# Attention queries projected already transposed, their parts sent over DRAM to the rows of each pair of heads

## What was changed

The projection has the weights `wq` as its stationary operand and the transposed norm as its moving one, so the queries come out with their features on partitions. ScalarE adds the bias (now one value per partition) and the scale while it evicts, and casts the high part; GpSimd subtracts the low part. SyncE stores each part to DRAM and reads it back by pairs of heads into `qT`: the high part twice, the low part once. The 96 rows of a pair are now three blocks of 32 (both heads' high, high, low), and the keys' split (`khl`) and the mask that puts each head's rows apart (`m32`) follow that order. The sixteen transposes, their four evictions and the two bias additions on VectorE are gone, and the scores wait once a unit for all its loads. In layer 1 SyncE issues these transfers between the early loads of expert weights.

```diff
+QIN = 16 * PARTS
...
+        qd = nc.dram_tensor("queries", (2, 2 * P, UN), F32).ap()
...
+            def queries_in(L, u):
+                U = NU * L + u
+                sp.wait_ge(s["q_high"], U + 1)
+                if U >= 3:
+                    sp.wait_ge(s["st_mm"], ME * (U - 2))
+                for part in range(2):
+                    if part == 1:
+                        sp.wait_ge(s["q_low"], U + 1)
+                    sp.dma_start(qd[part].rearrange("(a p) n -> p a n", a=2), qhl[:, part]).then_inc(s["q_out"], 16)
+                    sp.wait_ge(s["q_out"], 16 * (2 * U + part + 1))
+                    for row in ((0, TC), (2 * TC,))[part]:
+                        sp.dma_start(qT[row:row + TC, U % 3].bitcast(F32), qd[part].rearrange("(j r) n -> r j n", j=NS)
+                                     ).then_inc(s["qT_in"], 16)
+
+            for u in range(NU):
+                queries_in(0, u)
             sp.wait_ge(s["cnt_mm"], 1)
             ffn(0)
...
-            for e in range(EARLY[1]):
-                sp.wait_ge(s["gathered"], 64 * (e + 1))
-                experts(1, e, e + 1)
+            for u in range(NU):
+                if u < EARLY[1]:
+                    sp.wait_ge(s["gathered"], 64 * (u + 1))
+                    experts(1, u, u + 1)
+                queries_in(1, u)
             ffn(1)
...
-                def q_low(u, x):
-                    gp.wait_ge(s["q_high"], NT * L + UT * u + x + 1)
-                    g.tensor_tensor(qhl[:, x, :, 2, :].bitcast(F32R), qf[:, x].rearrange("p (h d) -> p h d", h=H),
-                                    qhl[:, x, :, 0, :], ALU.subtract).then_inc(s["q_low"], 1)
+                def q_low(u):
+                    gp.wait_ge(s["q_high"], NU * L + u + 1)
+                    g.tensor_tensor(qhl[:, 1].bitcast(F32R), qf, qhl[:, 0], ALU.subtract).then_inc(s["q_low"], 1)
...
-                    for k in range(KC):
-                        m = t.matmul(bD[:, 0:D], xnT[:, k, x * P:(x + 1) * P], wq[:, k, :], start=k == 0, stop=k == KC - 1)
+                def queries(u):
+                    U = NU * L + u
+                    pe.wait_ge(s["xnT_cp"], U + 1)
+                    turn_free()
+                    for a in range(2):
+                        for k in range(KC):
+                            m = t.matmul(bT[:, a * UN:(a + 1) * UN], wq[:, k, a * P:(a + 1) * P], xnT[:, k, :],
+                                         start=k == 0, stop=k == KC - 1)
                     m.then_inc(s["q_mm"], 1)
-                    out_read_by("q_biased", T + 1)
-
-                def q_turned(u, x, half):
-                    T = NT * L + UT * u + x
-                    pe.wait_ge(s["q_low"], T + 1)
-                    turn_free()
-                    for a in range(4):
-                        h = HP * (4 * half + a)
-                        m = transpose(bT[0:PK, a * P:(a + 1) * P], qhl[:, x, h:h + HP].rearrange("p h r d -> p (h r d)"))
-                    m.then_inc(s["qT_mm"], 1)
-                    turned_by("qT_cp", 2 * T + half + 1)
+                    turned_by("qf_in", 2 * U + 2)
...
                 def scores(u, i):
...
-                    if j % 4 == 0:
-                        pe.wait_ge(s["qT_cp"], 2 * T + j // 4 + 1)
+                    U = NU * L + u
+                    if i == 0:
+                        pe.wait_ge(s["qT_in"], QIN * (U + 1))
...
                     on(a, scores, 4)
-                    on(n, queries, 0)
                     on(p, weigh, 1)
                     on(a, scores, 5)
-                    on(r, norm2_turned)
-                    on(n, queries, 1)
+                    on(n, queries)
                     on(a, scores, 6)
                     on(e, scores_turned, 0)
+                    on(r, norm2_turned)
                     on(a, scores, 7)
...
+                def q_full(u):
+                    U = NU * L + u
+                    ac.wait_ge(s["q_bias_scaled"], L + 1)
+                    ac.wait_ge(s["q_mm"], U + 1)
+                    if U > 0:
+                        ac.wait_ge(s["q_low"], U)
+                    for a_ in range(2):
+                        a.activation(qf[:, a_], bT[:, a_ * UN:(a_ + 1) * UN], ACT.Identity, bias=bq[:, a_:a_ + 1], scale=SCALE
+                                     ).then_inc(s["qf_in"], 1)
+
+                def q_high(u):
+                    U = NU * L + u
+                    ac.wait_ge(s["qf_in"], 2 * U + 2)
+                    if U > 0:
+                        ac.wait_ge(s["qT_in"], QIN * U)
+                    a.copy(qhl[:, 0].bitcast(F32R), qf).then_inc(s["q_high"], 1)
...
-                    on(n, q_high, 0)
                     on(p, sums_ln, 1)
                     on(p, sums_out, 1)
+                    on(n, q_full)
+                    on(n, q_high)
+                    on(e, exponent, 0)
                     on(r, x2T_out)
```

More of the change, by code:

```diff
@@ L85 @@
 PT = ME * 2 * UN
-QHL = UT * H * PARTS * DH
+QHL = 2 * 2 * UN
+QIN = 16 * PARTS
 SCRATCH = VX + VT + QHL + 2 * UN + 2 * UN + 2 * UT * D + UT * HP * C + UT * P + P + C
@@ L91 @@
 EARLY = [(SECOND - PT) // n for n in SW]
-PACK1 = 2 * KC * D + 4 * D
+PACK1 = 2 * KC * D + 3 * D + KC
 PACK = PACK1 + 2 * KC * D
-CONSTS = 24
+CONSTS = 26
 def program(nc, x, ctxt, pack0, pack1, w13, w2, gate, gbias, u1, u2, eidx, ewts, fbias, out):
@@ L134, in program @@
         probs = low.rearrange("p (m n) -> p m n", m=ME)
-        qhl = upper(QHL).rearrange("p (x h r d) -> p x h r d", x=UT, h=H, r=PARTS)
+        qhl = upper(QHL).rearrange("p (r a n) -> p r a n", r=2, a=2)
         recs = upper(2 * UN).rearrange("p (a n) -> p a n", a=2)
@@ L145, in program @@
         khl = low[:, 2 * NB * D:2 * NB * D + 2 * NB * H * PARTS * DH].rearrange(
-            "p (b t h r d) -> p b t h r d", b=NB, t=2, h=H, r=PARTS)
+            "p (b t j r m) -> p b t j r m", b=NB, t=2, j=NS, r=PARTS)
         vtail = low[:, PT - D:PT]
         fw = arena[:, ATT + KBLK + KZ:ATT + KBLK + KZ + 2 * max(FW)].rearrange("p (u n) -> p u n", u=2)
-        acts = qhl.rearrange("p x h r d -> p (x h r d)")
+        acts = qhl.rearrange("p r a n -> p (r a n)")
         hidT = sb("hidT", [P, 2, F1])
@@ L155, in program @@
         xn = hid[:, 0:UT * D].rearrange("p (x d) -> p x d", x=UT)
-        qf = hid[:, UT * D:2 * UT * D].rearrange("p (x d) -> p x d", x=UT)
+        qf = hid[:, UT * D:2 * UT * D].rearrange("p (a n) -> p a n", a=2)
         xnT = other[:, 0:KC * UN].rearrange("p (k n) -> p k n", k=KC)
@@ L165, in program @@
         wq, wo = (pack[:, PACK - (n + 1) * KC * D:PACK - n * KC * D].rearrange("p (k n) -> p k n", k=KC) for n in range(2))
-        bv, bq, bk, bo = (pack[:, PACK1 - (4 - n) * D:PACK1 - (3 - n) * D] for n in range(4))
-        m48 = sb("m48", [P, HP])
+        bv, bk, bo = (pack[:, 2 * KC * D + n * D:2 * KC * D + (n + 1) * D] for n in range(3))
+        bq = pack[:, PACK1 - KC:PACK1]
+        mine = sb("mine", [P, PARTS + 1, HP])
+        m32 = sb("m32", [P, HP])
         ident = sb("ident", [P, P])
@@ L253, in program @@
             q_bias_scaled bofb_in
-            stat1 var1 ln1 rstd1 nmr1 xn1 bo_added xnT_mm xnT_cp q_mm q_biased q_high q_low qT_mm qT_cp
+            stat1 var1 ln1 rstd1 nmr1 xn1 bo_added xnT_mm xnT_cp q_mm qf_in q_high q_low q_out qT_in
             score_mm masked maxed m_high m_low mT_mm m_cp st_mm exped pv_mm ln_s recs_in oT_in y_mm resid
@@ L425, in const @@
                 m.then_inc(s["consts"], 1)
-            for t, v in ((ident[:], 0.0), (zero, 0.0), (m48[:], 1.0), (ustrict[:], 1.0), (ones[:], 1.0),
+            for t, v in ((ident[:], 0.0), (zero, 0.0), (mine[:], 1.0), (ustrict[:], 1.0), (ones[:], 1.0),
                          (eps[:], EPS), (cum[:], 0.0), (cum1[:], 0.0),
@@ L445, in _ @@
             select(ustrict[:], ALU.is_gt, 0.0, 0, [[1, P]], -1)
-            select(m48[:], ALU.is_ge, 0.0, 0, [[-PARTS * DH, HP]], 1)
+            select(mine[:], ALU.is_ge, 0.0, 0, [[-TC, PARTS + 1], [-DH, HP]], 1)
             select(sel16[:], ALU.not_equal, 1.0, -PK, [[-1, H]], 1)
@@ L452, in _ @@
             gp.wait_ge(s["consts"], made[0])
-            select(m48[:], ALU.is_ge, 0.0, PARTS * DH - 1, [[PARTS * DH, HP]], -1)
+            select(mine[:], ALU.is_ge, 0.0, DH - 1, [[TC, PARTS + 1], [DH, HP]], -1)
             select(sel16[:], ALU.not_equal, 1.0, -PK - H, [[-1, H]], 1)
@@ L459, in _ @@
                                     by_half[:, a, 0].unsqueeze(2).broadcast_to((P, HP, DH))))
+            const(g.tensor_tensor(mine[:, 0:2], mine[:, 0:2], mine[:, 2:4], ALU.add))
+            gp.wait_ge(s["consts"], made[0])
+            const(g.tensor_tensor(m32[:], mine[:, 0], mine[:, 1], ALU.add))
             assert made[0] == CONSTS
@@ L498, in k_low @@
                         m = g.tensor_tensor(khl[0:rows, b, part, :, 1, :].bitcast(F32R),
-                                            kf[0:rows, b, part].rearrange("p (h d) -> p h d", h=H),
```

(76 more changed lines are left out.)

## What the kernel has to compute

```python
# x (2, 1024, 256), ctx_1024 (2, 154, 256), 16 heads of 16, float32
q = layernorm(x) @ Wq.T + bq          # scaled by 1/sqrt(16) in the kernel
k = ctx @ Wk.T + bk
v = ctx @ Wv.T + bv
scores = einsum('bhtd,bhcd->bhtc', q, k)      # layer 1: causal mask
x = x + softmax(scores) @ v -> (2, 1024, 256) @ Wo.T + bo
x = x + experts(layernorm(x))         # layer 0: 9 experts, top 2 of sigmoid gates
                                      # layer 1: 8 experts, given routes
```

## The kernel as it stood

| What | before |
|---|---|
| timed | 1018.77 us (1018.15 to 1019.6) |
| profiled execution, its time / its span | 1021.45 / 1019.8 us |
| TensorE busy, whole span | 873.7 us, 86% |
| VectorE / ScalarE / GpSimd busy | 355.5 / 366.4 / 196.7 us |
| TensorE busy in 90 to 105 us (layer 0's attention), granted clock | 14.82 of 15 us, 1.00 |
| TensorE busy in 720 to 740 us (layer 1's attention), granted clock | 15.36 of 20 us, 0.91 |
| transposes out of `arena`, 128 x 96 blocks and others (L597) | 384, 74.4 us busy |
| their evictions to `qT` (L1004) | 64, 582 ns each |

### Its profile

The page is one execution under the profiler, slowest core; times in us unless marked ns, Lnnn a source line. Parts: engine busy times, 40 slices in busy tenths (PEclk is TensorE's granted clock), DMA queues, the critical chain, the costliest instruction groups (busy, mean ns, idle before and its releaser), DMA issues. The chain is left out here.

```text
span 1019.8 us, 18723 instructions
## 1 busy us (share of the span) xinstructions
PE 873.7 (86%) x6606; PEld 732.7 (72%) x6607; DVE 355.5 (35%) x1022; ACT 366.4 (36%) x748; POOL 196.7 (19%) x270
## 2 busy tenths in 40 slices
PE   6689999973999999999999645997898699999970
PEld 3366777643999999999999333765575489999960
DVE  5366677423312111211211427676655100000003
ACT  2467777631221212212112142675574422121210
POOL 3121142222000000000000623233341000000015
PEclk9589999975999999999999755898998989999995
DMA  8400010106566566566554212201110354745414
GB/s 299 168 1 2 2 37 27 43 26 227 204 242 221 204 226 235 205 222 233 214 207 195 78 56 82 101 21 43 42 38 7 155 209 164 238 165 199 163 61 123
DMA packets 33757, 137.24 MB, mean 135 GB/s; under 512 B 5952, under 2 KB 17344, under 8 KB 24096
## 3 DMA queue, kind: packets, MB, share of 16 engines
q1 hardware_dynamic: 26064, 115.57, 31.8%
q0 software_dynamic: 7632, 20.85, 6.0%
HBM read 117.52 MB, written 18.87 MB: 134 GB/s over the span
## 5 line engine op out<-in xcount | busy, mean ns | idle before, releaser
L912 PE MATMUL bank<-xtT,arena 128*128 128x128 f32 x2496 | 292.5, 277 | 0.0
L912 PEld LDWEIGHTS bank<-xtT,arena 128*128 128x128 f32 x2496 | 287.5, 194 | 0.1
L921 PE MATMUL bank<-arena,hidT 128*128 (+1 forms) x848 | 193.7, 379 | 1.4 <-DVE xy L1540 1.4
L921 PEld LDWEIGHTS bank<-arena,hidT 128*128 128x128 f32 x848 | 156.3, 190 | 20.8 <-issue 2.2
L569 POOL DMA_DIRECT2D ffn<-xy x63 | 34.2, 542 | 510.0 <-DVE xy L1540 510.0
L703 PE MATMUL bank<-fast 96*128 96x308 f32 x256 | 95.4, 388 | 33.9 <-DVE nmax L1338 32.7
L1338 DVE TENSOR_REDUCE nmax<-bank 128x2 f32<-128x308 f32 x224 | 102.5, 471 | 62.2 <-PE bank L703 61.0
L1540 DVE COPY xy<-bank 128x256 f32<-128x256 f32 x63 | 26.8, 425 | 234.5 <-PE bank L921 234.5
L1020 ACT ACTIVATE arena<-bank 128x512 f32<-128x512 f32 x160 | 90.4, 598 | 11.9 <-PE bank L735 6.7
L703 PEld LDWEIGHTS bank<-fast 96*128 96x128 f32 x256 | 51.7, 207 | 57.7 <-DVE nmax L1338 38.9
L597 PE MATMUL bank<-ident,arena 128*96 128x128 f32 (+2 forms) x384 | 74.4, 309 | 16.4 <-ACT fast L1004 5.3
(11 more groups left out here) (177 smaller groups left out, 956.0 us busy)
## 6 DMA issues: line engine op xcount, KB each, us to landing
arena<-in_w SPq DMA_DIRECT2D x40, 1408.0 KB, 6.1
arena<-in_u SPq DMA_DIRECT2D x31, 1024.0 KB, 4.9
xy<-rows SPq DMA_DIRECT2D x63, 128.0 KB, 5.0
ffn<-xy POOLq DMA_DIRECT2D x63, 128.0 KB, 3.7
arena<-in_w SPq DMA_DIRECT2D x9, 768.0 KB, 9.6
rows<-xtT SPq DMA_DIRECT2D x17, 128.0 KB, 4.8
pack<-in_pack SPq DMA_DIRECT2D x2, 1024.0 KB, 7.1
X<-in_x SPq DMA_DIRECT2D x1, 1792.0 KB, 7.8
```

Of the source, the lines that this page charges most:

```text
L912: m = t.matmul(dst, w[:, k, n * P:(n + 1) * P], xtT[:, u, k, :], start=k == 0, stop=k == KC - 1)
L921: m = t.matmul(mY[:, 0:D], hidT[:, u, c * P:(c + 1) * P], arena[:, bass.ds(e * SW[L] + c * D, D)], start=c == 0, stop=c == nk - 1)
```

## Expected

TensorE's in-order work, nearly never idle in layer 0's attention, was taken to set the time. Fourteen units at 4.0 us lost against 2.5 won, plus the first units: 1018.8 + 21 + 3 = 1043 us, range 1012 to 1075.

## Measured

Slower: a run takes 4.2% more time than it did.

The changed kernel takes 1061.49 us (median of 4 runs, 1059.2 to 1063.71) against 1019.11 us before (4 runs): a ratio of 1.0417, 95% interval [1.0393, 1.0441], or +42.4 us.

The account below looks back on a forecast made before the run.

Parts of the forecast that it names:

- the direction: Whole kernel: predicted slower with chance 0.80, against 0.16 for faster and 0.04 for within 0.2%.
- The length of the chain: Layer 0, query projection to last load: evictions, cast and three 256 KB transfers end at 115.7 us, 4.0 after TensorE wants it.
- Fourteen full waits: Seven units in each layer: each loses 4.0 us waiting against 2.5 won, +1.5 us a unit, +21 us in all.
- The lower clock: TensorE at the gaps: they may also cost some clock, given no price beyond the range.
- what falls away from it counts in full: TensorE in layer 0's attention: its order sets the time, so removing sixteen transposes wins some 2.5 us a unit.
- The forecast of +24: Whole kernel: +21 us from fourteen units and +3 for the layers' first units, on 1018.8, giving 1043 us.

## Looking back

### Why the direction was right, and two terms were not

**Outcome and main cause.** The kernel went from 1019.1 to 1061.5 us, +42.4. The main cause is that the scores of each unit, at the head of TensorE's in-order list, wait for a chain of dependent transfers over DRAM. With every transfer still made but only each layer's first unit waited for, the kernel took 1024.6 us: the waits, with the lower clock behind them, cost 36.9 us. With the later units' transfers left out altogether it took 1023.1 us, so traffic and contention cost some 1.5 us, which is within the noise.

**The length of the chain was nearly right.** The prediction put 10.6 us between the end of the query projection and the arrival of the last load, and a gap of 4.0 us. In the changed kernel's last full unit without gates the projection ended at 98.72 us and the scores started at 110.59, 11.9 us, and TensorE was idle 3.73 us. That the gap fits better than the chain is luck: TensorE's other work between projection and scores took 8.1 us where the prediction had 6.6. By parts: first store 2.16 us (estimated 2.6), second store behind two loads 3.98 (3.5), last load alone 3.28 (2.6). The Trainium skill's page "DMA: Bandwidth & Descriptors", section "Anatomy of one DMA — SWDGE (gpsimd) path", gives a fixed cost of about 2.0 us plus bytes / 436e3, for transfers issued from GpSimd; for 256 KB that makes an estimate of 2.6 us. These transfers were issued by SyncE, and the trace has one below it and two above.

**Fourteen full waits were too many.** The prediction charged 4.0 us to each of fourteen units, 56 us. The trace shows 43.0 us of idle time ahead of these units' first scores: 0, 0, 1.2 and 2.1 us at the ends of layer 0's four units with gates, 0.8 once in layer 1, and 3.4 to 6.9 in the nine others. The unit with which the prediction worked (queries projected at 104.08 us before the change) is one with gates, and its counterpart did not wait at all: there TensorE itself was late, with the same four matmuls of the output projection taking 2.05 instead of 1.03 us. Both the lower clock and the moved gate steps (below) can have made these units longer; how much each did was not separated. Direct proof that the chain's length acts: with both stores issued ahead of the loads, it shrank from 10.3 to 8.8 us and the kernel to 1051.9 us.

**The lower clock had been left without a price.** Behind the gap the granted clock is lower. 24 matmuls of the weighting by V took 2.79 us right after the 3.73 us gap and 1.50 us before the change, and over four units of layer 0 the granted clock fell from 0.98 to 0.87. The Trainium skill's page "TensorE: Matmul & The Clock Gate", section "What's actually happening", says that a gate sets the clock to 1.2 or 2.4 GHz by how busy TensorE has been; the trace agrees, with 0.50 from 60 to 75 us, where TensorE was busy for 6.55 of 15 us.

**The failed step: "what falls away from it counts in full".** The prediction credited the sixteen transposes with 2.5 us a unit, 35 us in all, since TensorE had been busy for 14.82 of 15 us. That credit was not there. Put back as dead work in the kernel without the later units' transfers, the same transposes cost 2.5 us in all (1023.1 to 1025.6), hardly more than the noise. Put back in the changed kernel, they cost nothing (1054.6 against 1061.5 us). A line that is 99% busy is not by that a line whose every piece counts.

Where the time went can be told in part. In the kernel without the later transfers, the two full units of layer 0 without gates took 17.5 and 17.9 us instead of 18.8 and 19.2, so about half of the 2.5 us did count there. It was lost elsewhere: layer 0's units with gates took 22.1, 22.7 and 21.9 us instead of 20.2, 20.8 and 20.5, and the three units of layer 1 after its first, which have no gates, 22.2, 20.8 and 21.0 instead of 20.0, 19.5 and 19.6. In these three TensorE waited 2.1, 1.3 and 1.3 us ahead of the query projection for ScalarE, a wait that the change had brought (see the second cost below). With the transposes put back as dead work, TensorE was idle 15.4 us less (span less busy time, 169.5 to 154.1 us in the profiled executions): it had waited 40.3 us for VectorE's maxima ahead of the scores and waits 32.3 then, as before the change (32.7). Such a wait looks like this in the kernel without the later transfers, from 136.5 to 142.5 us:

```profile
136.49 1.55 DVE L1346 CAST arena<-nmax 128x16 fp32r<-128x16 f32 x1
...
136.72 1.28 POOL L500 TENSOR_TENSOR X<-X,pack 128x512 f32<-128x512 f32 x1
...
136.99 0.60 PE L629 MATMUL bank<-ident,hidT 128*128 128x128 f32 x4
...
137.96 0.18 DVE L1427 TENSOR_TENSOR sel<-oh,bank 128x36 f32<-128x36 f32 x1
...
138.63 0.17 DVE L1441 TENSOR_SCALAR idx<-posf 128x4 int32<-128x4 f32 x1
138.71 0.47 DVE L1337 TENSOR_REDUCE nmax<-bank 128x2 f32<-128x308 f32 x1
...
139.23 0.41 PE L727 MATMUL bank<-fast 96*128 96x308 f32 x1 [1.64 <-DVE nmax L1337]
...
139.57 2.60 PE L786 MATMUL bank<-arena 128*32 128x256 f32 x24
```

VectorE is still at the routing steps of the last unit (L1427 to L1441) and takes the new unit's first maximum only at 138.71 us. The next score matmul needs that maximum's bank and has been held up for 1.64 us. Behind it the 24 matmuls take 2.60 us instead of 1.50. What made VectorE so late is its cast at 136.49 us: it took 1.55 us and ended at 138.04, as GpSimd's addition did (138.00); one unit earlier, at 116.60 us, without an addition beside it, the same cast took 0.17 us, TensorE's wait was 0.47 us and the 24 matmuls took 1.50. And with the transposes put back as dead work the wait is still there at this place, 1.35 us behind a VectorE step of 1.98 us beside the same addition, with 2.79 us for the 24 matmuls. So the case shows what a short wait can cost, but not that the missing transposes made it. The same kernel's windows over four units, layer 0:

```profile
70.30:150.50 80.20, 72.36 (x655) 53.46 (x654) 50.06 (x163) 55.32 (x110) 14.17 (x12) 0.93 0.02 8
```

It is 80.2 us against 79.5 before the change, with 69 matmuls fewer and a clock of 0.93 instead of 0.98.

**A second, smaller cost had been overlooked: the new order on the engines.** The change moved the gates' steps later in the lists of TensorE, ScalarE and VectorE. It also put the query projection into the PSUM bank that the turned maxima use, so that the projection now waits for ScalarE's copy of them, as in layer 1 of the kernel without the later transfers:

```profile
660.90 1.97 PE L713 MATMUL bank<-hidT,pack 128*128 128x256 f32 x8 [1.31 <-ACT fast L1028]
```

There are six such waits in that kernel, 8.4 us in all, 6.9 us in the changed kernel's trace, and none of this kind before, when the projections had another bank. With the gates' steps back in their old places and the query projection one step later, they shrank to 0.2 us and the time fell from 1023.1 to 1015.4 us. So 7.7 us are the price of the new order, about what separates the kernel without waits from a small gain. How it divides between the gates' steps and the shared bank was not separated; layer 1, which has no gates, did not get shorter by it (167.0 against 164.4 us between the first and the last cast).

**The sum as it came out**, each term being the difference of two kernels in the order given: waits and the clock behind them +36.9 (1061.5 to 1024.6); traffic +1.5 (to 1023.1); the new order +7.7 (to 1015.4); and what is left for the transposes, the evictions and VectorE's bias additions together, 1015.4 against 1017.7 us of the kernel before, about -2.3. That makes +43.8, beside +42.4 measured (the runs come from different sets, so 1 to 2 us of this is noise). The forecast of +24 came about as +59 for waits and -35 for transposes: both too large, and the second by far more. That a sum of two such terms came out on the right side and in the range is in part luck, as the two errors had opposite signs.

**What stays open.** How the 37 us divide between idle time and lower clock wasn't isolated; no run holds TensorE busy during the wait without other effects. Nor is it shown that the missing transposes themselves brought the waits for VectorE; only one of these was read, and that one has GpSimd's addition in it.

### What to carry to other kernels

Before crediting work that is taken off a busy engine, put the same work back as dead instructions (or think of that run): here the engine waited more as soon as it had less to do. A detour over DRAM made of dependent transfers costs what of its latency the consumer's engine can't fill, and everything behind the consumer in an in-order list waits too; the way out to try, not run here, is to start it a whole stage earlier. Shortening such a chain pays only in the units that wait for it.

### What the runs showed of the hardware

- Transfers of 256 KB from SyncE's queue in the changed kernel: a store from 128 partitions let its waiter go after 2.15 to 2.3 us in 13 of 16 units (2.8, 3.2 and 8.1 in the others); a store behind two loads after 3.7 to 5.7 us; the scores started 3.2 to 3.9 us after a load into 32 partitions was issued alone, where they waited for it. Three such loads issued together took 5.3 us in the unit read.
- A wait of 1.64 us of TensorE in an otherwise busy stretch was followed by matmuls at the lower clock (24 in 2.60 us, against 1.50; granted clock 0.61 from 139.5 to 143.9 us). The same 24 took 2.79 us behind a wait of 3.73 us. The length of the wait alone does not tell: with the gates' steps in their old places, a wait of 1.76 us (to 137.46 us) was followed by the same 24 in 1.50 us, at a granted clock of 1.00.
- A small step of VectorE that falls beside GpSimd's 128x512 addition can last until that ends: a 128x16 cast took 1.55 us instead of 0.17 and ended 0.04 us after it. The kernel before shows the same (a 128x16 step of 1.20 us at 87.87 us beside the addition at 87.76).
- Adding 256 useless matmuls to a kernel whose TensorE waits did not make it slower (1054.6 against 1061.5 us) and went with a higher mean granted clock, 0.90 against 0.88.
